# A two-group instead of a three-group lag between normalisation and node norms in a fused graph-convolution kernel

### Which function is being tuned?

```
h = maximum(layernorm(x over the 512 nodes), 0)
xn = transpose(h, (2, 0, 1))                       # nodes, batch, length
x_norm = xn / maximum(norm(xn over length), 1e-12)
mean_sim = einsum('nbl,mbl->nm', x_norm, x_norm) / B
# behind it: the 153 most similar nodes of each row, degree normalisation,
xw = einsum('nbl,lo->nbo', xn, weight)
out = x + transpose(einsum('sd,sbl->dbl', An, xw) + bias)
```

### What was edited?

LEAD goes from 3 to 2, and the group numbers and loop bounds that depended on it follow. VectorE takes the first `bn_stats` of the next group ahead of the wait for the summed squares, and from step 3 on the second one ahead of the wait for the root. ScalarE takes the root after the second `relu` from step 1 on. TensorE gets six multiplications by zeros in the fill.

```diff
-    LEAD = 3
+    LEAD = 2
+    LATE_ROOT = range(1, NG + LEAD)
 # ScalarE
                 if new:
                     relu(0)
-                if i < NG + LEAD:
-                    act.wait_ge(power_ready, q + 1)
-                    nc.scalar.activation(root[:, i % 2], power[:, i % 4], ACT.Sqrt).then_inc(root_ready, 1)
+                if i < NG + LEAD and not late:
+                    take_root()
                 if new:
                     square(0)
                     relu(1)
+                if i < NG + LEAD and late:
+                    take_root()
 # VectorE
+                if 1 <= i and i + 1 < NG:
+                    bn_stats(q + 1, i + 1, 0)
                 if LEAD <= i < NG + LEAD:
                     dve.wait_ge(summed, (q - LEAD + 1) * G)
...
-                if i + 1 < NG:
-                    bn_stats(q + 1, i + 1, 0)
+                if LEAD < i and i + 1 < NG:
+                    bn_stats(q + 1, i + 1, 1).then_inc(stats_ready, 1)
                 if live:
                     dve.wait_ge(root_ready, q + 1)
                     newton[0]()
-                if i + 1 < NG:
-                    bn_stats(q + 1, i + 1, 1).then_inc(stats_ready, 1)
                 if live:
                     newton[1]()
...
+                if i == 0:
+                    bn_stats(q + 1, i + 1, 0)
+                if i <= LEAD:
+                    bn_stats(q + 1, i + 1, 1).then_inc(stats_ready, 1)
+                    dve.wait_ge(stats_ready, q + 2)
 # TensorE
                 for j in range(G):
-                    if 0 <= i - 4 < NG:
+                    if 0 <= i - 1 - LEAD < NG:
                         broadcast(j)
                 for j in range(G):
                     if 0 <= i - 2 < NG:
                         sum_squares(j)
-                    if 0 <= i - 5 < NG:
-                        gram_step((q - 5) * G + j, i - 5 == NG - 1 and j == G - 1)
+                    if i - 2 < LEAD - 1:
+                        add_zeros(3)
+                    if 0 <= i - 2 - LEAD < NG:
+                        gram_step((q - 2 - LEAD) * G + j, i - 2 - LEAD == NG - 1 and j == G - 1)
+            def add_zeros(count):
+                for k in range(count):
+                    nc.tensor.matmul(gram[k % 3][:], zeros[:, 0:P], zeros[:], start=False, stop=False,
+                                     skip_group_check=True)
```

More of the change, by code:

```diff
@@ L306, in first_half @@
                                                 ALU.subtract).then_inc(square_split[j], 1)
-                    if 0 <= i - 4 < NG:
-                        b, k = (q - 4) * G + j, ((i - 4) * G + j) % 4
+                    if 0 <= i - 1 - LEAD < NG:
+                        b, k = (q - 1 - LEAD) * G + j, ((i - 1 - LEAD) * G + j) % 4
                         pool.wait_ge(hi_ready, b + 1)
@@ L321, in _ @@
                 first_half(q, q)
-            with pool.Fori(5, 33, 4) as q:
+            with pool.Fori(5, 30, 4) as q:
                 for i in range(5, 9):
                     first_half(q + (i - 5), i)
-            for q in range(33, NG + 4):
+            for q in range(33, NG + LEAD + 1):
                 first_half(q, q)
@@ L375, in hi_part, with take_root @@
                 def hi_part(j):
-                    b = (q - 4) * G + j
+                    b = (q - 1 - LEAD) * G + j
                     act.wait_ge(wide_ready, b + 1)
-                    nc.scalar.activation(parts[:, b, 0, :], wide[:, ((i - 4) * G + j) % 4],
+                    nc.scalar.activation(parts[:, b, 0, :], wide[:, ((i - 1 - LEAD) * G + j) % 4],
                                          ACT.Copy).then_inc(hi_ready, 1)
-                new, old = 0 <= i - 1 < NG, 0 <= i - 4 < NG
+                new, old = 0 <= i - 1 < NG, 0 <= i - 1 - LEAD < NG
+                def take_root():
+                    act.wait_ge(power_ready, q + 1)
+                    nc.scalar.activation(root[:, i % 2], power[:, i % 4], ACT.Sqrt).then_inc(root_ready, 1)
+                late = i in LATE_ROOT
                 if new:
                     relu(0)
-                if i < NG + LEAD:
-                    act.wait_ge(power_ready, q + 1)
-                    nc.scalar.activation(root[:, i % 2], power[:, i % 4], ACT.Sqrt).then_inc(root_ready, 1)
+                if i < NG + LEAD and not late:
+                    take_root()
                 if new:
@@ L398, in _ @@
                 first_half(q, q)
-            with act.Fori(5, 33, 4) as q:
+            with act.Fori(5, 30, 4) as q:
                 for i in range(5, 9):
                     first_half(q + (i - 5), i)
-            for q in range(33, NG + 4):
+            for q in range(33, NG + LEAD + 1):
                 first_half(q, q)
@@ L509, in unit_vectors @@
                 def unit_vectors(j):
-                    b, u = (q - 4) * G + j, (i - 4) % NS
+                    b, u = (q - 1 - LEAD) * G + j, (i - 1 - LEAD) % NS
                     dve.wait_ge(bcast_ready, b + 1)
-                    if i - 4 >= 2:
+                    if i - 1 - LEAD >= 2:
                         dve.wait_ge(lo_ready, b - 3)
@@ L548, in first_half @@
                     newton[3]().then_inc(inv_ready, 1)
-                if i + 1 < NG:
+                if i > LEAD and i + 1 < NG:
                     dve.wait_ge(stats_ready, q + 2)
@@ L574, in _ @@
                 first_half(q, q)
-            with dve.Fori(6, 30, 4) as q:
+            with dve.Fori(6, 27, 4) as q:
                 for i in range(6, 10):
@@ L582, in _ @@
                                     apply_absolute_value=True).then_inc(w_first_max, 1)
-            for q in range(NG, NG + 3):
+            for q in range(NG, NG + LEAD):
                 first_half(q, q)
@@ L599, in _ @@
             nc.vector.tensor_tensor(w_lo[:], w[:], w_hi[:], ALU.subtract).then_inc(w_split_ready, 1)
-            first_half(NG + 3, NG + 3)
+            first_half(NG + LEAD, NG + LEAD)
             at = 5
@@ L855, in broadcast @@
                 def broadcast(j):
-                    b, r = (q - 4) * G + j, (i - 1) % NS
+                    b, r = (q - 1 - LEAD) * G + j, (i - 1) % NS
                     if j == 0:
                         pe.wait_ge(inv_ready, q)
-                    if i - 4 >= 1:
+                    if i - 1 - LEAD >= 1:
                         pe.wait_ge(wide_ready, b - 1)
@@ L910, in gram_step @@
                     last.then_inc(gram_done, 1)
+            def add_zeros(count):
+                for k in range(count):
+                    nc.tensor.matmul(gram[k % 3][:], zeros[:, 0:P], zeros[:], start=False, stop=False,
+                                     skip_group_check=True)
             for q in range(2, 5):
                 first_half(q, q)
-            with pe.Fori(5, 33, 4) as q:
+            with pe.Fori(5, 30, 4) as q:
                 for i in range(5, 9):
                     first_half(q + (i - 5), i)
-            for q in range(33, NG + 4):
+            for q in range(33, NG + LEAD + 1):
                 first_half(q, q)
@@ L937, in _ @@
                 project(b)
-            first_half(NG + 4, NG + 4)
+            first_half(NG + LEAD + 1, NG + LEAD + 1)
             for b in range(FIRST, 4):
```

### Where does the old version spend its time?

How to read it: one execution, slowest core, us unless ns; L and a number is a source line. 1 busy time by engine, 2 the same in 40 slices (tenths; PEclk the granted TensorE clock), 3 DMA queues, 4 the chain that set the end, 5 groups by cost and what they waited for, 6 DMA issues and landing times.

```text
span 375.2 us, 11088 instructions
## 1 busy us (share of the span) xinstructions
PE 353.5 (94%) x3254; PEld 236.6 (63%) x3254; DVE 240.6 (64%) x693; ACT 238.5 (64%) x401; POOL 219.8 (59%) x237
## 2 busy tenths in 40 slices
PE   2489999999999999999998999999999999999996
PEld 0368878787878787899997444444444444444442
DVE  5878887787878764399957454545545545455442
ACT  2989998888989884388879444443444434444440
POOL 0799999999999998510301643444444434444430
PEclk9999999999999999999999999999999999999999
DMA  6433433334343106000000255666566766556622
GB/s 231 163 121 117 148 128 112 112 112 130 124 137 112 56 1 225 2 2 3 3 2 3 89 193 190 200 224 209 191 193 190 224 200 202 204 183 218 223 112 112
DMA packets 26450, 50.64 MB, mean 135 GB/s; under 512 B 1728, under 2 KB 1856, under 8 KB 26432
## 3 DMA queue, kind: packets, MB, share of 16 engines
q1 hardware_dynamic: 26432, 50.40, 40.9%
HBM read 33.62 MB, written 16.78 MB: 134 GB/s over the span
## 4 chain that ended last, share of the span: by engine, by line
PE 90%; ACT 3%; DVE 2%; DMA 2%; issue 1%; SPq 0%; ACTq 0%; DVEq 0%
PE gram L997 11%; PE gram L998 11%; PE gram L999 11%; PE gram L900 10%; PE bank L864 8%; PE gram L905 6%; PE gram L907 6%; PE cross L902 4%; PE own_bank L999 4%; PE own_bank L998 4%; PE own_bank L997 4%; DMA x_ring<-in_x_dram 2%; PE bank L928 2%; PE bank L929 2%; PE bank L930 2%; PE small L883 2%
## 5 line engine op out<-in xcount | busy, mean ns | idle before, releaser
L337 POOL TENSOR_TENSOR parts<-wide,parts 128x512 f32 x64 | 74.0, 1159 | 101.7 <-ACT parts L412 101.7
L412 ACT ACTIVATE parts<-wide 128x512 f32 (+1 forms) x64 | 40.4, 633 | 85.4 <-DVE wide L814 85.4
L900 PE MATMUL gram<-parts 128*128 (+4 forms) x256 | 77.1, 303 | 1.0
L310 POOL TENSOR_TENSOR parts<-wide,parts 128x512 f32 (+1 forms) x64 | 74.7, 1170 | 3.7 <-ACT parts L378 3.7
L825 DVE SCALAR_TENSOR_TENSOR h_ring<-gram,out_scale,x_ring 128x512 f32<-128x512 f32 x48 | 36.0, 751 | 63.5 <-PE gram L999 63.5
L997 PE MATMUL gram<-an_hi,parts 128*128 128x512 f16 x192 | 72.8, 379 | 1.4 <-ACT parts L408 1.4
L305 POOL TENSOR_TENSOR squares_lo<-squares 128x512 f16<-128x512 f32 x64 | 67.2, 1050 | 10.3 <-ACT squares L372 10.3
L998 PE MATMUL gram<-an_hi,parts 128*128 128x512 f16 x192 | 72.8, 379 | 0.0
L999 PE MATMUL gram<-an_lo,parts 128*128 128x512 f16 x192 | 72.8, 379 | 0.0
L902 PE MATMUL cross<-parts 128*128 (+1 forms) x256 | 56.4, 220 | 0.0
L378 ACT ACTIVATE parts<-wide 128x512 f32 (+1 forms) x64 | 39.8, 623 | 22.2 <-DVE wide L514 22.2
(11 more groups left out here) (144 smaller groups left out, 687.0 us busy)
## 6 DMA issues: line engine op xcount, KB each, us to landing
x_ring<-in_x_dram SPq DMA_DIRECT2D x63, 512.0 KB, 4.0
out_dram<-h_ring SPq DMA_DIRECT2D x31, 512.0 KB, 3.0
x_ring<-in_x_dram SPq DMA_DIRECT2D x2, 256.0 KB, 2.7
out_dram<-h_ring SPq DMA_DIRECT2D x2, 256.0 KB, 2.0
w<-in_adj_dram SPq DMA_DIRECT2D x1, 64.0 KB, 5.4
bias_t<-in_L_gnn_bias_dram SPq DMA_DIRECT2D x1, 0.5 KB, 5.6
```

What stands on the lines that cost most here:

```text
L310: nc.gpsimd.tensor_tensor(parts[:, b, 1, :], wide[:, k], parts[:, b, 0, :], ALU.subtract).then_inc(lo_ready, 1)
L337: nc.gpsimd.tensor_tensor(parts[:, b, 1, :], wide[:, k], parts[:, b, 0, :], ALU.subtract).then_inc(xw_lo, 1)
L900: nc.tensor.matmul(gram_row[i], hi_i, parts[:, b, 0, i * P:N], start=False, stop=final and i == NC - 1, skip_group_check=True)
```

### What were the times without the change?

| What | Value |
|---|---|
| median of 3 runs | 378.55 us (376.94 to 378.81) |
| profiled execution, its span | 377.14 us, 375.2 us |
| TensorE busy | 353.5 us, 94% of the span |
| VectorE, ScalarE busy | 240.6 us (64%), 238.5 us (64%) |
| GpSimd busy | 219.8 us (59%) |
| TensorE, GpSimd busy from 30 to 60 us | 29.61 us, 30.00 us of 30 |
| the same from 60 to 100 us | 39.05 us, 40.00 us of 40 |
| granted TensorE clock, whole span | 1.0 |

### What was expected?

The prediction took a closed TensorE-VectorE chain to bound the first half at 5.5 us a step: 378.55 us + 33 us (1.14 us over about 29 steps) - 2 us for the fill = 410 us, between 400 and 420 us.

### What happened to the run time?

Change in run time: +12.0%.

The changed kernel took 423.12 us (median of 6 runs, 422.12 to 423.56) against 377.86 us for the kernel before (median of 6 runs, 376.93 to 378.81): 45.3 us longer, a ratio of 1.120 with a 95% interval of 1.117 to 1.122. The direction was as forecast; the time lies 3 us above the top of the forecast range of 400 to 420 us, and the loss is 45 us where 31 us were forecast.

What follows compares the result with a forecast made beforehand.

Steps and rivals of the forecast that it cites:

- the fill: Start of the first half: the first broadcast starts earlier, which gives back some 2 us.
- the closed chain: First half, TensorE to VectorE and back: a lag of two makes each step one closed chain of 5.5 us.
- the 2 us of slack: First half, lag of three: the inverse is ready about 2 us before the broadcast that needs it.
- the other outcome that it named: First half: inverse arrives before second Gram step ends, GpSimd keeps 4.36 us, 376.5 us; chances 0.04 faster, 0.03 no change.
- the length of a step: First half: each step takes 5.5 us instead of 4.36 us, losing 1.14 us over about 29 steps, 33 us.
- VectorE's part: First-half step, from power through second statistics, reciprocal and Newton operations to the inverse: 2.5 us.
- TensorE's part: First-half step, from TensorE's broadcast through the sums to VectorE's power: 2.97 us.
- the count of 29: First half: about 29 steps were taken to lose 1.14 us each, 33 us together.
- the late root: ScalarE's root in the first half: claimed hidden behind VectorE's power and second statistics (0.11 + about 0.6 us), no added cost.
- both near their limit: First half before the change: TensorE starts a step every 4.14 us at 60 us, GpSimd is busy all the time.

### Why the direction was right and the size was not

**The main cause.** The lag of two closes a ring. TensorE's step q broadcasts, runs a Gram step and sums the second squares; VectorE's step q needs those sums for its power, and only its inverse lets TensorE begin step q + 1. Averaged over 16 steps of the changed kernel, the way from the broadcast to the power took 3.25 us, from there to the end of the inverse 2.56 us, and to the next broadcast 0.14 us: 5.95 us, the whole step, where a step had been 4.39 us. With the lag of two and ScalarE's root put back to its old place the kernel took 423.25 us, with the lag of three and the root there 378.56 us: between these two only the lag differs (with the loop bounds, first steps and zero multiplications that follow it), and it is worth the whole 45 us.

**Right: the closed chain.** The prediction read from the waits in the program that VectorE's step q would wait for sums of TensorE's own step q, and that the 2 us of slack which an inverse had before would turn into waiting. The trace shows TensorE waiting about 0.8 us for the inverse in each step and VectorE about 2.1 us for the sums; the other outcome that it named, an inverse that still arrives in time, did not come about. Two runs that shorten the chain at different places show that it is closed: with VectorE's second statistics of the next group moved behind the inverse, the way from power to inverse fell by 0.22 us and the step by 0.22 us (416.54 us); with each Gram step taken one step later, a wait of 0.27 us for GpSimd went and the step fell by 0.28 us (416.92 us).

**Right: the fill.** Some 2 us were forecast from an earlier first broadcast, and it began 2.2 us earlier. It did not last: the fourth broadcast, at 31.55 us, was already 0.9 us behind the one before.

**Wrong: the length of a step.** This is the term that was mis-sized. A step was forecast at 5.5 us, 1.14 us lost in each of 29 steps; it was 5.91 us on average from the first broadcast to the last, 1.53 us lost in each of 31 steps. VectorE's part was right (2.5 us forecast, 2.56 us measured). TensorE's part, from its broadcast to VectorE's power, was taken over from the kernel before as 2.97 us and was 3.25 us: the first Gram step now waits 0.27 us for GpSimd's remainder, whose input leaves VectorE late in the same ring, a second way round that the prediction had not followed. With each Gram step taken one step later that wait was gone and this part measured 2.97 us. And 0.14 us from the inverse's end to the broadcast was not counted. The Trainium skill's "Perfetto Trace Analysis", section "Per-instruction lifecycle: what the profiler-reported window actually captures", says that the propagation of a semaphore falls outside an instruction's profiled window; the 0.14 us between the two records agrees with it. Of the 14 us by which the lost time was larger, 11 us come from the longer step and 3 us from the two steps that the count of 29 left out. The slow early steps are no cause of their own: the one from 18.23 to 25.98 us took 7.75 us, but the same step had taken 6.67 us before.

**Not seen: the late root is a cost of its own.** The prediction took the root to be hidden behind the statistics and gave its new place no price. In the changed kernel that held (root done at 65.21 us, reciprocal at 65.48 us). But with only the lag put back to three the kernel took 401.16 us: with the root behind the second `relu`, seven ScalarE instructions from a rounding to the root, then VectorE's reciprocal and first product, follow each other in a ring of 5.21 us. It does not show in the change's time, since TensorE's ring of 5.95 us is longer; with the lag of two kept and the root put back, the kernel took 423.25 us, no gain.

**What set the step before.** The prediction called GpSimd and TensorE both near their limit, with a step of 4.14 us at 60 us; that was the shortest of four lengths, up to 4.86 us, that came in turn, and its sum rightly went by the average. Over 16 steps GpSimd was busy 4.39 us of the 4.39 us of a step before, and 4.43 us of 5.95 us after: the step of before was GpSimd's own work. TensorE was shown busy 39.05 of 40 us from 60 to 100 us, and yet four steps from 30.66 to 47.14 us took only 4.12 us each, while GpSimd already took 4.39 us a step. The Trainium skill's "Perfetto Trace Analysis", section "Identifying the Most-Contended Engine", says that the busy share of matrix multiplications is not a good measure of how close TensorE is to its roofline; the trace agrees in that a TensorE shown busy 98% of the time was not the limit.

### What carries over to other kernels?

When a lag between engines is shortened, write down, for each wait, which step of the other engine it now names; where these waits lead round from one step of an engine to its own next step, the step is at least the sum of the ways round, however little each engine has to do. Walk that ring with every wait on it, those through third engines too, since the longest of several rings sets the step and mending one can show the next. Undo the parts of a change singly and together: the costs of two rings need not add, and a part that cost 23 us alone here cost nothing beside another.

### What was not expected of the hardware?

The costs of two rings did not add; the longer one set the time. The late root alone cost 23 us at a lag of three (401.16 against 378.56 us with everything else alike) and nothing at a lag of two (423.12 against 423.25 us). Summing both halves' squares ahead of TensorE's Gram steps, which takes the Gram step out of its ring, brought 406.56 us instead of the 378 us expected; in that run's trace a ring through GpSimd's remainder took 5.37 us. Three different rings, over TensorE (5.95 us), over ScalarE (5.21 us) and over GpSimd (5.37 us), each measured in another kernel, lay within 0.8 us of each other.

In the fill after the change the granted clock was 1.00 from 12 to 16 us, 0.50 (the level of 1.2 GHz) from 18 to 22 us and 1.00 (2.4 GHz) again from 24 us on. Eight broadcasts took 1.09 us at 13.92 us, then 1.97 us at 18.23 us after TensorE had been idle for 2.84 us, and 1.08 us from 25.98 us on. That this costs more than before is not shown: the first two broadcasts of the kernel before, at 16.10 and 19.87 us, took 1.97 us each as well, although its record shows a granted clock of 1.00 there.
